# Every output weight chunk of the first attention layer as float32r pairs, with the adapter chunks loaded and summed later

### Which function is being tuned?

```python
x = x + L0_xattn(layernorm(x), ctx, ctx, pos, mask, Wq, Wk, Wv, Wo)   # 32 heads, 8 KV heads of 128, rotary, mask; Wo: 4096 x 512
x = x + L0_ffn(layernorm(x), w_gate, ..., inv_inter)                  # int8-style quantised SwiGLU, 512 -> 256 -> 512
x = x + L1_xattn(layernorm(x), ctx, Wq, Wk, Wv, Wo)                   # 16 heads, 4 KV heads of 96, keys from ctx and x
# last layer, on x = layernorm(x), without a residual:
A_eff = einsum('bn,nri->bri', gate, lora_A)     # 16 adapters, rank 32, one-hot gate of a batch group
B_eff = einsum('bn,nor->bor', gate, lora_B)
out = x @ kernel + bias + B_eff (A_eff x) + lora_B_shared (lora_A_shared x)
```

### Which lines change?

All eight output chunks of the first layer are split; the split attention rows get two buffers; raw slots go from 10 to 9. The drain of ScalarE and VectorE splits o6 and o7 first, then the feed-forward weights GU and DN. A and B move in the load order from between o5 and o7 to behind the chunks r. GpSimd weights them (four products of 128x512 each) and adds them up (three sums each) between its work for the second attention layer; TensorE sums the partition groups inside that layer's drain, in ps_t, and ScalarE copies the results there. The buffer declarations and `dve_rows_lo`, where at_h and at_l gain an index, are left out of the diff.

```diff
@@ -49,9 +49,9 @@
-RAW_SLOTS, RING_SLOTS = 10, 3
-UNITS_SPLIT = (0, 2, 4)
+RAW_SLOTS, RING_SLOTS = 9, 3
+UNITS_SPLIT = (0, 1, 2, 3, 4, 5, 6, 7)
 CHUNKS = [("K0", P, KE, E)]
@@ -60,14 +60,15 @@
     CHUNKS += _pair if _g else _pair[::-1]
-CHUNKS += [("GU", P, KE, 2 * INTER), ("o5", P, KE, E), ("DN", P, INTER // P, E), ("A", P, KE, E), ("o6", P, KE, E), ("B", P, KE, E), ("o7", P, KE, E)]
+CHUNKS += [("GU", P, KE, 2 * INTER), ("o5", P, KE, E), ("DN", P, INTER // P, E), ("o6", P, KE, E), ("o7", P, KE, E)]
 CHUNKS += [("KX", P, KE, G1 * D1), ("VX", P, KE, G1 * D1)]
-CHUNKS += [(f"r{_g}", P, KE, HPG * D1) for _g in range(G1)] + [(f"p{_g}", P, THIRDS, E) for _g in range(G1)] + [("KN", P, KE, E)]
+CHUNKS += [(f"r{_g}", P, KE, HPG * D1) for _g in range(G1)] + [("A", P, KE, E), ("B", P, KE, E)]
+CHUNKS += [(f"p{_g}", P, THIRDS, E) for _g in range(G1)] + [("KN", P, KE, E)]
 NAMES = [c[0] for c in CHUNKS]
...
 WHOLE = ["K0", "V0", "q0", "q1", "K1", "q2", "V1"] + [_n for _g in range(OUT_LAG, G0) for _n in (f"q{_g}", f"o{_g - OUT_LAG}") if _n not in [f"o{_u}" for _u in UNITS_SPLIT]]
-WHOLE += ["o5", "o6", "o7"] + [f"r{_g}" for _g in range(G1)] + [f"p{_g}" for _g in range(G1)] + ["KN"]
+WHOLE += [f"o{_u}" for _u in range(G0 - OUT_LAG, G0) if _u not in UNITS_SPLIT] + [f"r{_g}" for _g in range(G1)] + [f"p{_g}" for _g in range(G1)] + ["KN"]
 KEPT = ["KX", "VX"]
@@ -79,7 +80,7 @@
 KEYS_QUERIES = ["K0", "q0", "q1", "K1"] + [f"q{g}" for g in range(2, G0)]
-PROJ = [n for n in WHOLE if n[0] in "KVq" and n != "KN"] + ["KX", "A", "B", "VX", "KL", "r0", "VL", "r1", "r2", "r3"]
+PROJ = [n for n in WHOLE if n[0] in "KVq" and n != "KN"] + ["KX", "VX", "KL", "r0", "VL", "r1", "r2", "r3"]
 TURNS = ["KX", "inter", "x2", "KL", "r0", "r1", "r2", "r3", "x3"]
@@ -263,7 +264,7 @@
         def factor_A():
-            return proj("A").rearrange("p (k n) -> p k n", k=KE)[:, :, 0:RANK]
+            return ps_t[:, 0:KE * RANK].rearrange("p (k n) -> p k n", k=KE)
         block = ctx.enter_context(nc.Block())
@@ -436,11 +437,11 @@
                     pe.wait_ge(s["w_lo"], halves_done(name, k // 2))
-                    pe.matmul(ps_y, at_h[:, k, :], wh[:, k, :], start=False, stop=False)
-                    pe.matmul(ps_y, at_h[:, k, :], wl[:, k, :], start=False, stop=False)
+                    pe.matmul(ps_y, at_h[:, u % 2, k, :], wh[:, k, :], start=False, stop=False)
+                    pe.matmul(ps_y, at_h[:, u % 2, k, :], wl[:, k, :], start=False, stop=False)
                 pe.wait_ge(s["at_lo"], UNITS_SPLIT.index(u) + 1)
                 for k in blocks:
-                    last = pe.matmul(ps_y, at_l[:, k, :], wh[:, k, :], start=False, stop=False)
+                    last = pe.matmul(ps_y, at_l[:, u % 2, k, :], wh[:, k, :], start=False, stop=u == G0 - 1 and k == n - 1)
                 if n - 1 in blocks:
@@ -460,17 +461,20 @@
                 pe_output(pe, i - OUT_LAG, (2 * h, 2 * h + 1))
-        def pe_fold(pe):
-            pe.wait_ge(s["lora_loaded"], 64)
-            proj_free(pe, "A")
-            pe.wait_ge(s["folded"], 4)
-            for k in range(KE):
-                last = pe.matmul(proj("A")[:, k * P:k * P + RANK], raw_view("A")[:, 0, k * P:k * P + P], eyes[:, :], start=True, stop=True)
+        def pe_fold(pe, name):
+            n = FOLDED.index(name)
+            if n == 0:
+                pe.wait_ge(s["lora_loaded"], 64)
+                pe.wait_ge(s["turn_taken"], TURNS.index("r3") + 1)
+            need(pe, s["fold_taken"], n)
+            pe.wait_ge(s["folded"], n + 1)
+            if n:
+                last = pe.matmul(ps_t[0:RANK, :], eyes[:, :], raw_view(name)[:, 0, :], start=True, stop=True)
+            else:
+                for k in range(KE):
+                    last = pe.matmul(ps_t[:, k * RANK:k * RANK + RANK], raw_view(name)[:, 0, k * P:k * P + P], eyes[:, :], start=True, stop=True)
             last.then_inc(s["fold_mm"], 1)
-            proj_free(pe, "B")
-            pe.wait_ge(s["folded"], 8)
-            pe.matmul(proj("B")[0:RANK, :], eyes[:, :], raw_view("B")[:, 0, :], start=True, stop=True).then_inc(s["fold_mm"], 1)
         def pe_gate_up(pe, m, high, low):
@@ -539,7 +543,6 @@
             pe_whole(pe, "KX", "KX", ctx_f)
-            pe_fold(pe)
             pe_turn_staged(pe, "KX", D1)
@@ -612,20 +615,20 @@
             pe_output(pe, G0 + 1, (0, 1))
+            pe_fold(pe, "A")
             pe_attend(pe, G0 + 2)
...
             pe_output(pe, G0 + 2, (2,))
+            pe_fold(pe, "B")
             pe_output(pe, G0 + 3)
...
             pe_warm_after(pe, ps_p, (s["ln_stats"], 5), (s["ln_aggr"], 4))
+            pe.wait_ge(s["fold_taken"], 2)
             pe_turn_x(pe, "x3", 3)
-            pe.wait_ge(s["lora_loaded"], 64)
-            for name in FOLDED:
-                pe.wait_ge(*proj_out(name))
             halves = out_parts()
@@ -710,7 +713,7 @@
             if u < G0:
-                dst = at_h[:, :, :] if u in UNITS_SPLIT else at[:, u % 2, :, :]
+                dst = at_h[:, u % 2, :, :] if u in UNITS_SPLIT else at[:, u % 2, :, :]
                 return [(dst.rearrange("p h (b q) -> p b h q", b=NB),
@@ -777,23 +780,22 @@
                     act_v0(act, 1)
+            for h in range(2):
+                act_hi(act, "o6", h)
             act_pT(act, G0 - 2)
...
             act_attn(act, G0 - 2)
-            act_hi(act, "GU", 0)
+            act_hi(act, "o7", 0)
             act_pT(act, G0 - 1)
+            act_hi(act, "o7", 1)
             act_attn(act, G0 - 1)
-            act_hi(act, "GU", 1)
-            for h in range(2):
-                act_hi(act, "DN", h)
+            for name in SCALED:
+                for h in range(2):
+                    act_hi(act, name, h)
             act.activation(eager[:, :], mhalf[:, :], ACT.Sigmoid)
             act_keys(act, "KX")
-            act.wait_ge(s["fold_mm"], 1)
-            act.activation(ae[:, :, 0:RANK], factor_A(), ACT.Copy).then_inc(taken[PROJ.index("A") % 2], 1)
-            act.wait_ge(s["fold_mm"], 2)
-            act.activation(be[0:RANK, :], proj("B")[0:RANK, :], ACT.Copy).then_inc(taken[PROJ.index("B") % 2], 1)
             act_k1T(act, "KX", 0)
@@ -831,8 +833,12 @@
             act_attn(act, G0 + 2)
+            act.wait_ge(s["fold_mm"], 1)
+            act.activation(ae[:, :, 0:RANK], factor_A(), ACT.Copy).then_inc(s["fold_taken"], 1)
             act_pT(act, G0 + 3)
             act_attn(act, G0 + 3)
+            act.wait_ge(s["fold_mm"], 2)
+            act.activation(be[0:RANK, :], ps_t[0:RANK, :], ACT.Copy).then_inc(s["fold_taken"], 1)
             act_x(act, "x3")
@@ -950,18 +956,6 @@
                .then_inc(taken[PROJ.index(name) % 2], 1)
-        def dve_fold(dve, name, c):
-            n = KE * FOLDED.index(name)
-            dve.wait_ge(s["lora_loaded"], 64)
-            dve.wait_ge(*loaded(name, c // (KE // 2)))
-            t = raw_view(name)
-            if c == 0:
-                dve.tensor_scalar(t[:, 0, :], t[:, 0, :], gates[:, 0:1], None, ALU.mult).then_inc(s["folded"], 1)
-                return
-            dve.wait_ge(s["folded"], n + c)
-            dve.scalar_tensor_tensor(t[:, 0, :], t[:, c, :], gates[:, c:c + 1], t[:, 0, :], ALU.mult, ALU.add).then_inc(s["folded"], 1)
         def dve_position(dve):
@@ -1043,16 +1037,14 @@
             dve_max(dve, G0 - 1)
+            dve_lo(dve, "o6", 0, 1)
             dve_rinv(dve, G0 - 1)
-            dve_lo(dve, "GU", 0)
-            for c in range(KE):
-                dve_fold(dve, "A", c)
-            dve_lo(dve, "GU", 1)
-            for h in range(2):
-                dve_lo(dve, "DN", h)
-            for c in range(KE):
-                dve_fold(dve, "B", c)
-            dve.wait_ge(s["raw_used"], WHOLE.index("o7") + 1)
+            dve_rows_lo(dve, G0 - 2)
+            dve_lo(dve, "o7", 0, 1)
+            dve_rows_lo(dve, G0 - 1)
+            for name in SCALED:
+                dve_lo(dve, name, 0, 1)
+            dve.wait_ge(*((s["ring_used"], G0) if G0 - 1 in UNITS_SPLIT else (s["raw_used"], WHOLE.index("o7") + 1)))
             dve_norm(dve, 2)
@@ -1110,6 +1102,23 @@
             pool.tensor_tensor(v, v, scales[:, :].unsqueeze(1).to_broadcast([P, v.shape[1], v.shape[2]]), ALU.mult).then_inc(s["w_scaled"], 1)
+        def pool_weigh(pool, name, c):
+            pool.wait_ge(s["lora_loaded"], 64)
+            pool.wait_ge(*loaded(name, c // (KE // 2)))
+            t = raw_view(name)[:, c, :]
+            pool.tensor_scalar(t, t, gates[:, c:c + 1], None, ALU.mult).then_inc(s["weighted"], 1)
+        def pool_sum(pool, name):
+            n = FOLDED.index(name)
+            t = raw_view(name)
+            pool.wait_ge(s["weighted"], 6 * n + 4)
+            pool.tensor_tensor(t[:, 0, :], t[:, 0, :], t[:, 2, :], ALU.add).then_inc(s["weighted"], 1)
+            pool.tensor_tensor(t[:, 1, :], t[:, 1, :], t[:, 3, :], ALU.add).then_inc(s["weighted"], 1)
+            pool.wait_ge(s["weighted"], 6 * n + 6)
```

(25 more changed lines are left out.)

### What did one profiled run look like?

How to read it: one execution, slowest core, us unless ns; L and a number is a source line. 1 busy time by engine, 2 the same in 40 slices (tenths; PEclk the granted TensorE clock), 3 DMA queues, 4 the chain that set the end, 5 groups by cost and what they waited for, 6 DMA issues and landing times.

```text
span 177.1 us, 2555 instructions; the slowest of 8 cores (173.3 to 177.1 us)
## 1 busy us (share of the span) xinstructions
PE 165.6 (94%) x920; PEld 122.3 (69%) x920; DVE 78.9 (45%) x158; ACT 56.5 (32%) x175; POOL 35.6 (20%) x39
## 2 busy tenths in 40 slices
PE   6669999999999999999997799999999997999993
PEld 6659589994978597768732358977566775554862
DVE  1012406667644763576339978265012335322521
ACT  2000110335423531353265406232226265632000
POOL 3101202244040404040878013000100222020100
PEclk9956999999999999999999699999999999999999
DMA  4898999999999999889999999995000000000001
GB/s 108 131 373 209 329 337 293 328 325 337 330 357 315 320 294 247 276 249 234 212 311 299 373 305 339 339 316 233 13 0 0 0 0 7 0 0 0 0 0 59
DMA packets 13036, 36.29 MB, mean 205 GB/s; under 512 B 2336, under 2 KB 2848, under 8 KB 13024
## 3 DMA queue, kind: packets, MB, share of 16 engines
q1 hardware_dynamic: 12976, 36.00, 66.9%
q0 software_dynamic: 48, 0.13, 0.2%
HBM read 35.87 MB, written 0.26 MB: 204 GB/s over the span
## 4 chain that ended last, share of the span: by engine, by line
PE 78%; DMA 14%; DVE 2%; ACT 1%; issue 1%; SPq 1%; DVEq 0%
PE ps_proj L345 20%; PE ps_proj L329 16%; PE ps_y L452 12%; DMA raw<-w_o 10%; PE ps_p L488 6%; DMA raw<-w_K 5%; PE ps_a L423 4%; PE ps_s L390 3%; PE ps_t L356 2%; PE ps_p L406 2%; PE ps_s L398 2%; PE ps_y L439 1%; DVE ring_l L842 1%; PE ps_s L640 1%; PE ps_y L640 1%
## 5 line engine op out<-in xcount | busy, mean ns | idle before, releaser
L452 PE MATMUL ps_y<-raw,at 128*128 128x512 f32 x64 | 32.7, 633 | 3.5 <-DMA raw<-w_o 2.1
L345 PEld LDWEIGHTS ps_proj<-x_f,raw 128*128 128x128 f32 x256 | 30.1, 192 | 2.1 <-issue 1.9
L345 PE MATMUL ps_proj<-x_f,raw 128*128 128x128 f32 x256 | 31.0, 276 | 0.0
L452 PEld LDWEIGHTS ps_y<-raw,at 128*128 128x128 f32 x64 | 11.7, 200 | 15.3 <-issue 13.7
L701 ACT ACTIVATE sm<-sm,negmax 128x64 f32<-128x64 f32 x32 | 10.8, 337 | 31.2 <-DVE negmax L924 31.2
L1104 POOL TENSOR_TENSOR qT<-staged,sines 128x512 f32<-128x512 f32 x8 | 10.2, 1276 | 46.8 <-DVE sines L904 46.8
L488 PEld LDWEIGHTS ps_p<-ident 128*128 128x128 f32 x122 | 16.5, 217 | 2.7 <-POOL ident L1123 1.5
L488 PE MATMUL ps_p<-ident 128*128 128x128 f32 x122 | 16.9, 301 | 1.5 <-POOL ident L1123 1.5
L901 DVE TENSOR_TENSOR staged<-ps_proj,ropeT 128x512 f32<-128x512 f32 x10 | 6.9, 692 | 17.9 <-PE ps_proj L345 15.1
L1117 POOL TENSOR_TENSOR sm<-sm,rinv 128x256 f32<-128x256 f32 (+1 forms) x12 | 9.1, 756 | 28.6 <-DVE rinv L932 28.6
L345 PE MATMUL ps_proj<-ctx_f,raw 128*128 128x128 f32 x64 | 11.2, 341 | 2.9 <-DMA raw<-w_K 2.9
(11 more groups left out here) (155 smaller groups left out, 223.5 us busy)
## 6 DMA issues: line engine op xcount, KB each, us to landing
raw<-w_q SPq DMA_DIRECT2D x16, 512.0 KB, 20.1
raw<-w_o SPq DMA_DIRECT2D x16, 512.0 KB, 19.7
raw<-w_r SPq DMA_DIRECT2D x8, 384.0 KB, 17.1
raw<-w_V SPq DMA_DIRECT2D x4, 512.0 KB, 16.4
raw<-w_p SPq DMA_DIRECT2D x4, 512.0 KB, 14.5
raw<-w_K SPq DMA_DIRECT2D x4, 256.0 KB, 8.2
raw<-w_K SPq DMA_DIRECT2D x2, 512.0 KB, 16.7
raw<-w_GU SPq DMA_DIRECT2D x2, 512.0 KB, 15.8
```

Of the source, the lines that this page charges most:

```text
L345: last = pe.matmul(proj(name)[:, i * P:i * P + P], w_[:, k, i * P:i * P + P], src[:, k, :], start=k == 0, stop=k == KE - 1)
L452: last = pe.matmul(ps_y, at[:, u % 2, k, :], raw_view(name)[:, k, :], start=False, stop=u in (G0 - 1, GROUPS - 1) and k == n - 1)
```

### What were the times without the change?

| | before |
|---|---|
| time, median of 3 runs (lowest to highest) | 180.64 us (178.43 to 181.37) |
| the profiled execution's own time | 179.04 us |
| span of its slowest core (all 8 cores: 173.3 to 177.1) | 177.1 us |
| busy: PE / PEld / DVE / ACT / POOL | 94% / 69% / 45% / 32% / 20% |
| PE busy in 20 to 90 us, in each 10 us | 10.00 of 10.00 |
| PE busy and granted clock in 90 to 100 us | 7.89 of 10.00, 0.92 |
| PE busy and granted clock in 100 to 110 us | 10.00 of 10.00, 0.91 |
| DVE / POOL busy in 90 to 100 us | 8.06 / 6.54 of 10.00 |
| DMA rate in 70 to 80, 80 to 90, 90 to 100, 100 to 110 us | 261, 253, 308, 329 GB/s |
| PE busy in 140 to 150, 150 to 160 us | 8.90, 10.00 of 10.00 |
| time of the whole span that the chain gives to PE / DMA | 78% / 14% |
| largest PE wait in 30 to 120 us | 2.1 us, output product, for DMA raw<-w_o |

### What did the forecast say?

TensorE was taken to set the pace up to the drain, then the last output chunk its end. -3.7 us in the drain plus 1.5 us for the folds, and a little from the clock, gave 178.0 us, between 174.5 and 181.5 us.

### What happened to the run time?

New time over old: 1.0104, so slower.

The changed kernel takes 180.62 us (median of 20 runs, 179.14 to 196.45); the kernel before, on the same chips, 180.06 us (20 runs, 176.95 to 181.37). The ratio is then 1.0104, 95% interval 1.006 to 1.0148: about 1%, 1.9 us, slower.

A forecast was written before the change was run, and what follows sets the result against it.

The forecast's parts named there:

- the first drain and norm 2: First layer's drain: output products end near 99.5 us, norm 2 near 100.5 us against 104.23 us, 3.7 us won.
- the wrong wait: First drain: o7, landing at 98.27 us, set the end; adapters loaded later land it about 6 us earlier, near 92 us.
- The base: Norm 2 before the change, taken as 104.23 us; the forecast gain of 3.7 us was counted from it.
- The split products: TensorE's output chunks: about 0.7 us saved per chunk, 1.3 us for o1 and o3, 2 us for o5, o6 and o7.
- ScalarE's split of a late o6: First drain: o6, near 89 us, split ahead of units 6 and 7, holds up both attention units by some 2 to 3 us.
- The fold in the second layer: Second layer's drain, where TensorE is full: both folds with weight loads and waits cost about 1.5 us.
- The clock: TensorE's granted clock does not fall, which brings a little more gain; no size given.
- The strongest counter-case: Second layer: GpSimd's fourteen 128x512 passes delay the probabilities; 5 us lost gives 183 us; slower by over 2% had 0.12.

### Why was the prediction wrong?

178.0 us was predicted, a gain of some 2 us; the kernel took 180.6 us against 180.1 us before, 1.0% (1.9 us) longer over the executions compared.

- **The main cause, and the step that failed: the first drain and norm 2.** The prediction named the splits of the feed-forward weights GU and DN on VectorE ahead of layer norm 2 but gave them no price, and put norm 2 at 100.5 us, 3.7 us won. On the median core it started at 102.4 us against 102.2 us before. TensorE's output products had ended 3 us before that, at 99.4 us (99.5 us was predicted). VectorE had 10 low parts of weight chunks there instead of 4 (a low part is what is left of a chunk beside ScalarE's high float32r part), and GpSimd multiplied GU and DN by their scales at the same time: low parts of 1.2 us took up to 3.4 us. Without these four scaling passes norm 2 started at 97.8 us; with the same passes on a scratch tile that nobody waits for, at 103.2 us. With only VectorE's low parts of GU and DN moved behind norm 2, it started at 98.8 us and the ratio to before was 0.9875 (0.9804 to 0.9945). So the gain of 4 us was there, and the added splits, slowed by the scaling passes, consumed it.
- **Where the gain came from: the wrong wait.** The prediction said that in the kernel before the landing of the last output chunk, o7, set the end of the drain, and that loading the adapters later would land it earlier. TensorE indeed no longer waits for an output chunk in the drain on any core, where it had waited 2.1 to 2.9 us on five. But norm 2 did not hang on that: on seven of the eight cores of the kernel before it started right behind VectorE's own sums of the adapters, of which the last 3 us stood directly ahead of it; this holds for the core that the prediction read, too, though TensorE ended only 0.6 us earlier there. With the adapter part of the change alone, norm 2 started at 98.2 us and the kernel took 174.9 us in two runs, against 179.4 to 181.1 us.
- **The base was one core.** The 104.23 us of norm 2 were those of core 3, the latest of the eight (101.5 to 104.2 us, median 102.2 us), with a late o7 and a granted clock of 0.79 from 96 to 104 us. A gain counted from there contains what other cores never lost.
- **The split products:** for o1 and o3, where VectorE has room, the scores of unit 7 end 0.8 us earlier than before (85.3 to 84.5 us), for 1.3 us predicted; other runs that split both had 84.3 to 85.3 us, so the size is not sure. For o5, o6 and o7, predicted at 2 us, the splits won nothing: with o0 to o5 split and the adapters late, norm 2 came at 100.3 us, against 98.2 us with three split. ScalarE's split of a late o6 holding up unit 6, predicted at 2 to 3 us, did happen on most cores: TensorE waited 0 to 2.6 us for unit 6's probabilities (median 1.8 us). It was not what set the end: on the five cores whose clock stayed full in the drain, 14.2 us passed from unit 7's scores to the end of the output products, whether this wait was 0 or 1.9 us.
- **The fold in the second layer** (TensorE's sums of the adapters' partition groups): 1.5 us predicted, 1.83 us measured on every core; with its products left out 1.46 us came back. The mechanism was right.
- **The clock:** the prediction counted on one that does not fall. Before, it fell on two cores (3 and 7), in the drain; after, it fell on five: on core 0 in the drain, on cores 6 and 7 in the drain and again in the feed-forward layer, on cores 1 and 5 in the feed-forward layer alone. On core 1, in 2 us windows (columns: window, its length, then busy of PE, PEld, DVE, ACT, POOL, the granted clock, DMA share, GB/s):

```profile
103.00:105.00 2.00, 0.64 (x4) 0.39 (x4) 1.26 (x5) 0.96 (x2) 0.55 (x1) 1.00 0.54 135
105.00:107.00 2.00, 1.08 (x5) 1.11 (x6) 1.93 (x4) 0.60 (x1) 1.60 (x2) 0.65 0.98 277
107.00:109.00 2.00, 2.00 (x11) 2.00 (x11) 1.89 (x6) 0.63 (x1) 0.16 (x1) 0.50 1.01 164
```

  0.50 is the level of 1.2 GHz. Those four cores took 20.2 to 20.3 us from norm 2 to the copy of x for the second layer, the other four 18.7 us; before, two took 20.0 and 20.4 us and six 18.7 to 19.0 us. With the low parts of GU and DN moved behind norm 2, or with the adapters alone late, no clock fell there and all eight agreed (19.6 and 19.3 us), though in the first of these it still fell in the drain on three cores. Ahead of the fall in the feed-forward layer TensorE had idled 1.2 and 1.9 us on core 1, for ScalarE's copy of KX and for norm 2; core 4 had the same two pauses and kept its clock, so they alone do not decide it, and the cause of the fall stays open.
- **The strongest counter-case** was GpSimd's adapter passes delaying the probabilities of the second layer, with 5 us lost. The kernel did end on the slow side, but not by that: the stretch of the second layer grew by 1.83 us in all, and 0.37 us of it was left to those passes at most. It was GpSimd's old work in the first drain that hurt, by slowing VectorE.

The sum on the median core: +0.2 us at norm 2, +0.7 us in the feed-forward layer, +1.8 us in the second layer, 2.7 us. The kernel is timed by its slowest core, and before that core stood 3 us above the median (177.1 against 174.2 us), after about 1 us (177.8 against 176.8 us); so the two profiled executions lie only 0.7 us apart (179.04 and 179.72 us), and over all that are compared it is 1.9 us.

### What carries over to other kernels?

Before work moves onto VectorE, list what else stands in its queue up to the next thing that everybody waits for, and what GpSimd does in the same microseconds: each VectorE instruction with two SBUF inputs beside a GpSimd pass has to be priced as both engines' work in a row. When a change has two parts, price each on every resource: here the part that looked like a side condition (the late adapters) alone brought the kernel from about 180 to 175 us, and the headline part (the splits) lost it again. A wait in the chain of the slowest core is not yet what holds the next stage: ask on every core which engine ended last ahead of it. Read base times from the median core, and the spread between cores separately.

### What did the runs show of the hardware?

- A VectorE subtraction of two SBUF tiles and a GpSimd product of two SBUF tiles took turns: 1.22 us became 3.40 us next to a pass of 2.35 us, which itself became 3.36 us behind an earlier subtraction. A VectorE instruction that reads PSUM and one SBUF tile kept its 0.68 us. A 128x4 VectorE instruction beside GpSimd's weighting took 0.55 instead of 0.17 us; that the weighting did it was not tried.
- On GpSimd a 128x512 product with a scalar per partition took 1.55 us, more than the sum of two such tiles, 1.27 us.
- The clock's fall cost 1.5 us in the feed-forward layer, on some cores and not on others with the same two pauses of TensorE (1.2 and 1.9 us) ahead of it. In the drain the core with the longest fall (0.50 to 0.54 from 88 to 94 us) took 16.5 us from unit 7's scores to the end of the output products, against 14.2 us. The kernel is timed by its slowest core, so a fall on any of the eight counts.
